# Attention scores from two fp32r parts with two heads in TensorE's row halves, and one ring of PSUM banks for maxima and transposes

### What does this kernel compute?

```python
# A (C is the same without the rotation, with biases)
Q, K = (_rope(Q), _rope(K))
scores = jnp.einsum('bhqd,bhkd->bhqk', Q, K) / jnp.sqrt(jnp.asarray(D_KV, x.dtype))
scores = jnp.where(causal, scores, jnp.asarray(-jnp.inf, scores.dtype))
attn = jax.nn.softmax(scores, axis=-1)
out = jnp.einsum('bhqk,bhkd->bhqd', attn, V)
# B
logf = jax.nn.log_sigmoid((x @ Wf.T + bf).astype(jnp.float32))
c = jnp.cumsum(logf, axis=1).transpose(0, 2, 1)
scores = jnp.einsum('bihd,bjhd->bhij', q, k).astype(jnp.float32) * scale
scores = scores + c[:, :, :, None] - c[:, :, None, :]
p = jax.nn.softmax(scores, axis=-1)
```

### Which lines change?

Queries and keys are split into two parts in rounded fp32 (fp32r, four bytes) and not into three in bf16. Three products of parts are left, 48 rows for a head of 16 (24 for a head of 8) and a few more for gate and maximum. Each head's rows then fit into 64 partitions: two heads of a group lie in partitions 0 to 63, two in 64 to 127. The blocks of pass 1 alternate between the halves; a pair of pass 2 takes one head of each. The mask is added in two bf16 products of 64 rows. The negated maximum is split after the transpose, in two parts and not three. The transposes take their bank from the ring of pass 1, which has three banks in the loop and not two. Without the rotation the parts are taken from PSUM directly.

```diff
-PAIRS = [(0, 0), (0, 1), (0, 2), (1, 0), (1, 1), (2, 0)]
-NP = len(PAIRS)
-PAD = 32
+NP = 3
+HALF = 64
+HALVES = P // HALF
+HPT = GH // HALVES
+PAIR_HEADS = [(0, 2), (1, 3)]
+P1_RING = (0, 1, 7)
...
-                per = CHUNK // n if CHUNK // n != 3 else 2
-                for h0 in range(0, GH, per):
-                    PASS1.append((half, n, h0, per, t, t // 4 == half))
+                per = min(CHUNK // n, HPT)
+                for slot in range(0, HPT, per):
+                    for side in range(HALVES):
+                        PASS1.append((half, n, side, slot, per, t, t // 4 == half))
...
-        p1_bank = lambda i: i % 6 if i < START else (i - START) % 2
+        p1_bank = lambda i: i % 6 if i < START else P1_RING[(i - START) % 3]
...
         def pass1(g, b):
                     for h in range(per):
-                        mm = pe.matmul(bank[:, h, :], aug_q[0:rows1, s, h0 + h, t * P:(t + 1) * P],
-                                       aug_k[0:rows1, s, h0 + h, half * CHUNK:half * CHUNK + n],
+                        mm = pe.matmul(bank[:, h, :], aug_q[r0:r0 + rows1, s, slot + h, t * P:(t + 1) * P],
+                                       aug_k[r0:r0 + rows1, s, slot + h, half * CHUNK:half * CHUNK + n],
                                        start=(h == 0), stop=(h == per - 1 and not masked), skip_group_check=True)
                     if masked:
-                        mm = pe.matmul(bank[:, :, n - P:n], idb[:], mask_q.unsqueeze(1).to_broadcast([P, per, P]),
-                                       start=False, stop=True, skip_group_check=True)
+                        for r in range(HALVES):
+                            later = masks[r0:r0 + HALF, 1, r, r * HALF:P]
+                            mm = pe.matmul(bank[:, :, n - P + r * HALF:n], masks[r0:r0 + HALF, 0, r, :],
+                                           later.unsqueeze(1).to_broadcast([HALF, per, P - r * HALF]),
+                                           start=False, stop=(r == HALVES - 1), skip_group_check=True)
...
         def pass2(g, k, pair):
-                    for a in range(2):
-                        h, bank = 2 * pair + a, 2 + 2 * (i % 2) + a
-                        mm = pe.matmul(ps[:, bank, 0:N], aug_k[0:rows2, s, h, j * P:(j + 1) * P],
-                                       aug_q[0:rows2, s, h, q0:q0 + N], start=True, stop=(j < 4 * c))
-                        if j >= 4 * c:
-                            mm = pe.matmul(ps[:, bank, 0:P], idb[:], mask_k, start=False, stop=True)
+                    bank = 2 + 2 * (i % 2)
+                    for a, h in enumerate(PAIR_HEADS[pair]):
+                        r0, slot = h // HPT * HALF, h % HPT
+                        mm = pe.matmul(ps[:, bank + a, 0:N], aug_k[r0:r0 + rows2, s, slot, j * P:(j + 1) * P],
+                                       aug_q[r0:r0 + rows2, s, slot, q0:q0 + N], start=True, stop=(j < 4 * c))
+                    if j >= 4 * c:
+                        for r in range(HALVES):
+                            for a, h in enumerate(PAIR_HEADS[pair]):
+                                r0 = h // HPT * HALF
+                                mm = pe.matmul(ps[:, bank + a, 0:(r + 1) * HALF], masks[r0:r0 + HALF, 0, r, :],
+                                               masks[r0:r0 + HALF, 2, r, 0:(r + 1) * HALF], start=False, stop=(r == HALVES - 1))
...
-                    settle(dve.tensor_tensor(m[:, 0, 4:, :], m[:, 0, 4:, :], m[:, 1, 4:, :], ALU.max))
-                    settle(dve.tensor_scalar(nm[:], m[:, 0].rearrange("p t h -> p h t"), -1.0, None, ALU.mult))
...
-                    settle(dve.tensor_copy(mparts[:, 0], nm[:]))
-                    settle(dve.tensor_tensor(nres[:], nm[:], mparts[:, 0], ALU.subtract))
-                    settle(dve.tensor_copy(mparts[:, 1], nres[:]))
-                    dve.tensor_tensor(mparts[:, 2], nres[:], mparts[:, 1], ALU.subtract).then_inc(mp_ready, 1)
+                    dve.tensor_tensor(m[:, 0, :, 4:], m[:, 0, :, 4:], m[:, 1, :, 4:], ALU.max).then_inc(mp_ready, 1)
...
-                    dve.tensor_copy(mT[0:96, g % 2, :], psb(MISC, 96, P)).then_inc(mT_ready, 1)
+                    settle(dve.tensor_scalar(mT[:, g % 2, 0], mm, -1.0, None, ALU.mult))
+                    dve.scalar_tensor_tensor(out=mT[:, g % 2, 1], in0=mm, scalar=-1.0, in1=mT[:, g % 2, 0].bitcast(F32),
+                                             op0=ALU.mult, op1=ALU.subtract).then_inc(mT_ready, 1)
...
-                def last_rest(n):
-                    dve.wait_ge(cast2, n + 1)
-                    dve.tensor_tensor(pt[n % 3][:, 2], rem[:, n % 2], pt[n % 3][:, 1], ALU.subtract).then_inc(rem2, 1)
+                def keep_lo(n):
+                    dve.wait_ge(hi_ready, n + 1)
+                    hi, lo = pt[n % 3][:, 0].bitcast(F32), pt[n % 3][:, 1]
+                    src = fsrc[:, n % 2] if rope else ps[:, QK + n % qk_banks, :]
...
+                        ins = dve.tensor_tensor(lo, src, hi, ALU.subtract)
+                    ins.then_inc(lo_ready, 1)
```

More of the change, by code:

```diff
@@ L112, in build @@
         u_sb = sb("u_sb", [P, 2, CHUNK])
[L113 to L117, removed]
+        mx = sb("mx", [P, 2, 2, GH, TILES])
+        mT = sb("mT", [GH * TILES, 2, 2, P], F32R)
         rec = sb("rec", [P, 4, GH])
@@ L139, in build @@
         idb = sb("idb", [P, P], BF16)
-        masks = sb("masks", [P, 2 * P], BF16)
-        mask_q = masks[:, 0:P]
-        mask_k = masks[:, P:2 * P]
+        masks = sb("masks", [P, 3, HALVES, P], BF16)
         onesf = sb("onesf", [P, 2])
@@ L272, in prologue @@
                 rounds = [(c0, min(ROUND, NL - c0)) for c0 in range(0, NL, ROUND)]
[L273 removed]
+                N_SMALL = 20
                 TR = 6
@@ L307, in _ @@
                              (adapter[:], io["adapter"]),
-                             (starts[:], io["starts"].partition_broadcast(LR))]
+                             (starts[:], io["starts"].partition_broadcast(LR)),
+                             (masks[:].rearrange("p a r n -> p (a r n)").bitcast(F32), io["masks"]),
+                             (ones_d, io["fill"])]
                     assert len(small) == N_SMALL
@@ L448, in _ @@
                                     if m == 0:
-                                        act.wait_ge(ld_fc, 48)
-                                        act.activation(masks[:], un[:, 0, :], ACT.Copy).then_inc(id_ready, 1)
+                                        act.wait_ge(ld_fc, 32)
                                     act.activation(wb[:, m, :], wraw[:, m, :], ACT.Copy).then_inc(absd, 1)
@@ L991, in build @@
         START = len(PASS1) + EARLY
-        p1_bank = lambda i: i % 6 if i < START else (i - START) % 2
+        p1_bank = lambda i: i % 6 if i < START else P1_RING[(i - START) % 3]
         def p1_before(i):
-            return max((j for j in range(max(0, i - 8), i) if p1_bank(j) == p1_bank(i)), default=-1) + 1
+            if i >= START:
+                return max(i - 2, START)
+            return max(i - 5, 0)
         def attention(ph, name, d, w, before, ffn, scale=1.0, q_scale=None, rope=False, bias=False, gates=False):
@@ L1005, in attention @@
             M = d + 1
[L1006 to L1009, removed]
+            gate_row = NP * d
+            m_row = gate_row + 2 if gates else gate_row
+            rows1, rows2 = m_row, m_row + 2
             sem = lambda s: ph.sem(f"{name}_{s}")
-            (p_ready, f_ready, r_ready, cos_ready, roped, src_ready, cast1, rem1, cast2, rem2, v_ready, v_kept,
+            (p_ready, f_ready, r_ready, cos_ready, roped, src_ready, hi_ready, lo_ready, v_ready, v_kept,
              z_ready, ones, gact, gdve, gstored) = (
-                sem(s) for s in ("p_ready", "f_ready", "r_ready", "cos_ready", "rope", "src_ready", "cast1", "rem1", "cast2",
-                                 "rem2", "v_ready", "v_kept", "z_ready", "ones", "gact", "gdve", "gstored"))
+                sem(s) for s in ("p_ready", "f_ready", "r_ready", "cos_ready", "rope", "src_ready", "hi_ready", "lo_ready",
+                                 "v_ready", "v_kept", "z_ready", "ones", "gact", "gdve", "gstored"))
             stored = [sem(f"stored{b}") for b in range(3)]
@@ L1022, in attention @@
             vh = v_aug[:, :, 0:heads * M].rearrange("p t (h e) -> p t h e", e=M)
-            n_load = NP + len(RUNS) + (1 if gates else 0)
+            n_load = HALVES * (5 if gates else 4)
             QK, ROT, V, ACC, MISC = 2, 4, 6, 6, 7
+            qk_banks = 2 if rope else 4
             two = lambda a: a.rearrange("p (b n) -> p b n", b=2)
@@ L1044, in attention @@
             g_log, g_min, g_cum = (stage[0:32, i * SEQ:(i + 1) * SEQ] for i in (1, 2, 3))
-            g_rem = g_log
-            last = 2 * SEQ * (SLOTS - 1)
-            g_pt = arena_k[0:32, last:last + 1536].bitcast(BF16).rearrange("p (r n) -> p r n", r=3)
+            g_pt = stage[0:32, 0:2 * SEQ].bitcast(F32R).rearrange("p (r n) -> p r n", r=2)
             def sp(sp):
@@ L1061, in load @@
```

(153 more changed lines are left out.)

88 lines of the change are left out of this document (35 added, 53 removed).

### Where does the old version spend its time?

The page is one execution under the profiler, slowest core; times in us unless marked ns, Lnnn a source line. Parts: engine busy times, 40 slices in busy tenths (PEclk is TensorE's granted clock), DMA queues, the critical chain, the costliest instruction groups (busy, mean ns, idle before and its releaser), DMA issues. The chain is left out here.

```text
span 2189.2 us, 31568 instructions
## 1 busy us (share of the span) xinstructions
PE 1881.5 (86%) x11664; PEld 1031.1 (47%) x11664; DVE 1467.1 (67%) x3002; ACT 1058.1 (48%) x1825; POOL 159.0 (7%) x137
## 2 busy tenths in 40 slices
PE   7677999789999897997776899978999988799777
PEld 5533437434444563436462343743444466343556
DVE  6768836478885457848766783547888545783876
ACT  5333563425666441565343256342566644256534
POOL 0310000000000000004131000000000000000413
PEclk9778999969999997998988799996999999699898
DMA  6037000331110116100013600043110012700001
GB/s 208 26 71 123 3 7 36 89 75 30 18 17 2 41 43 118 17 1 1 6 43 90 107 2 19 23 89 75 32 17 17 2 41 50 120 8 1 0 9 41
DMA packets 48994, 94.17 MB, mean 43 GB/s; under 512 B 9864, under 2 KB 42296, under 8 KB 43384
## 3 DMA queue, kind: packets, MB, share of 16 engines
q1 hardware_dynamic: 48832, 92.07, 19.5%
HBM read 67.70 MB, written 23.56 MB: 42 GB/s over the span
## 5 line engine op out<-in xcount | busy, mean ns | idle before, releaser
L1375 DVE TENSOR_REDUCE mx<-ps 128x1 f32<-128x512 f32 (+3 forms) x1216 | 749.8, 660 | 164.1 <-PE ps L1171 102.1
L1354 ACT ACTIVATE probs<-ps 128x1024 f32<-128x1024 f32 (+3 forms) x768 | 587.4, 810 | 348.6 <-PE ps L1190 247.4
L1167 PE MATMUL ps<-arena_k,arena_q 83*128 83x512 bf16 (+7 forms) x1536 | 477.0, 361 | 68.1 <-DMA arena_k<-parts_scratch 27.9
L1187 PE MATMUL ps<-arena_q,arena_k 99*128 99x512 bf16 (+7 forms) x1536 | 401.7, 331 | 14.9 <-ACT probs L1354 7.4
L1167 PEld LDWEIGHTS ps<-arena_k,arena_q 96*128 96x128 bf16 (+1 forms) x1536 | 140.9, 104 | 434.1 <-DVE mx L1375 312.7
L1206 PE MATMUL ps<-probs,v_aug 128*9 128x512 f32 (+7 forms) x3072 | 322.3, 492 | 0.0
L1187 PEld LDWEIGHTS ps<-arena_q,arena_k 99*128 99x128 bf16 (+1 forms) x1536 | 149.8, 99 | 143.4 <-ACT probs L1354 57.1
L1190 PE MATMUL ps<-masks,idb 128*128 128x128 bf16 x1024 | 202.8, 223 | 0.0
L1171 PE MATMUL ps<-masks,idb 128*128 128x128 bf16 (+2 forms) x704 | 190.4, 270 | 0.0
L672 ACT ACTIVATE sd<-var 128x1 f32<-128x1 f32 x144 | 29.2, 203 | 229.0 <-DVE var L625 229.0
L1405 DVE RECIPROCAL rec<-ps 128x16 f32<-128x16 f32 x64 | 16.1, 251 | 158.0 <-PE ps L1217 158.0
(11 more groups left out here) (179 smaller groups left out, 2933.8 us busy)
## 6 DMA issues: line engine op xcount, KB each, us to landing
parts_scratch<-attn_tok SPq DMA_DIRECT2D x36, 384.0 KB, 3.1
arena_q<-parts_scratch SPq DMA_DIRECT2D x96, 128.0 KB, 7.3
wL_lo<-wlo_scratch SPq DMA_DIRECT2D x4, 2144.0 KB, 7.8
arena_k<-parts_scratch SPq DMA_DIRECT2D x16, 384.0 KB, 6.8
arena_q<-parts_scratch SPq DMA_DIRECT2D x96, 64.0 KB
parts_scratch<-un SPq DMA_DIRECT2D x12, 384.0 KB, 3.0
arena_k<-parts_scratch SPq DMA_DIRECT2D x16, 256.0 KB, 8.6
arena_k<-parts_scratch SPq DMA_DIRECT2D x32, 128.0 KB, 9.7
```

The lines of the kernel that those rows point to most:

```text
L1167: mm = pe.matmul(bank[:, h, :], aug_q[0:rows1, s, h0 + h, t * P:(t + 1) * P], aug_k[0:rows1, s, h0 + h, half * CHUNK:half * CHUNK + n], st ...
L1187: mm = pe.matmul(ps[:, bank, 0:N], aug_k[0:rows2, s, h, j * P:(j + 1) * P], aug_q[0:rows2, s, h, q0:q0 + N], start=True, stop=(j < 4 * c))
L1354: act.activation(probs[:, i % 4, :, 0:N], ps[:, b:b + 2, 0:N], ACT.Exp, scale=scale).then_inc(exp_done, 1)
L1375: dve.tensor_reduce(mx[:, g % 2, half, t, h0:h0 + per], ps[:, p1_bank(i), 0:per * n].rearrange("p (h n) -> p h n", h=per), AX, ALU.max).th ...
```

### What were the times without the change?

| what | before |
|---|---|
| median of three | 2192.03 us |
| profiled execution | 2190.88 us, span 2189.2 us |
| TensorE busy | 1881.5 us (86%) |
| VectorE busy | 1467.1 us (67%) |
| ScalarE busy | 1058.1 us (48%) |
| pass 1 products, busy | 477.0 us, 1,536 of them |
| pass 2 products, busy | 401.7 us, 1,536 of them |
| causal masks, both passes, busy | 393.2 us, 1,728 products |
| maxima on VectorE | 749.8 us, 1,216 of them |

### Faster or slower?

The kernel now needs 20.2% more time.

The changed kernel takes 2635.07 us in the median of four executions (2633.07 to 2641.7), against 2193.05 us of the kernel before on the same chip: a ratio of 1.2024, with a 95% interval of 1.1996 to 1.2051. That is 442 us more. The profiled execution has a span of 2640.0 us. The mean granted clock of the profiled execution is 0.732; it was 0.915.

What follows compares the result with a forecast made beforehand. TensorE was taken to pace the head loop, with VectorE as long after the change; 2192 less 86 (26 full groups), 6 (six last groups) and 20 (projections) gave 2080 us. It predicted 2082 us, range 2035 to 2160.

Steps and rivals of the forecast that it cites:

- a granted clock of 1.00 in the head loop: Full group of the head loop: TensorE sets the pace, 27.07 of 27.50 us busy at granted clock 1.00.
- The way to slower that was named: Head loop: halves don't overlap, a group takes about 29 us, kernel ends near 2,215 us; slower overall had chance 0.11.
- The saving of 3.3 us per full group: Head loop: two equal engines with waits give about 24.2 us, so 3.3 us less in 26 full groups, 86 us.
- 5 to 6 us off TensorE: Each head-loop group: pairing unmasked blocks, and pass 2 fully, takes 5 to 6 us off TensorE, leaving 22, with VectorE as long.
- A window of 27.5 us with 24 activations: Head loop: a 27.50 us stretch with 24 activations was read as about one group's exponentials.
- The 20 us from the projections: Projections: one rounding and one 690 ns subtraction fewer per job, put at 20 us over six segments.

### Why was the prediction wrong?

**The clock was taken as given.** The prediction read a granted clock of 1.00 in the head loop, priced every term at it, and forecast 2,082 us (its terms add up to 2,080 us). It put a fall of the clock at nothing. The main cause of the outcome is that the change lowers it. In attention B, where heads have 8 features, the products went from 83 and 86 rows of the array (32 of them padding) to 26 and 28. TensorE is busy all the time there, yet its granted clock is 0.50, 1.2 GHz, and a group of four heads takes 65.5 us where it took 32.0. The two B loops make up 443 us, against a measured loss of 442 us (2635.1 against 2193.1 us). With 36 rows of padding per half put back, and nothing else, the clock is 1.00, a group takes 30.1 us and the kernel 2180.6 us. With the kernel before stripped of its 32 rows of padding the clock falls to 0.53 in bf16 without any halves, and the kernel takes 2676.0 us.

**A second cost sits in the same rows, and the prediction had no term for it either.** At 32 rows and fewer, products and 64-row masks change places more slowly. At a clock of 0.50 in both, B's first group takes 62.2 us with products of 28 or 32 rows and 46.9 us with 36. With 34 and 36 rows the kernel takes 2301.7 us, with 30 and 32 rows 2618.5 us. Above that step the clock is half restored: it alternates between its two levels. Of the 35.4 us between a group of B without padding (65.5) and with it (30.1), about 15 us are this second cost and about 20 us the clock, an estimate from the first groups of B. Rows held lower the clock by themselves: 34 and 36 rows gave 0.50 to 0.82, 62 and 64 gave 1.00, with nothing else in the products different. Whether the slower change of places lowers it as well stays open: with both heads of a pair in one half, attention C held 1.00 with 48 and 50 rows beside masks of 64, while the kernel before without padding, with 51 and 54 rows beside masks of 128, fell to 0.53; the two also differ in type.

**The way to slower that was named did not happen.** It was that the two halves do not overlap, and it was given 2,215 us. Two products of 512 columns, one of each half, pass in 0.23 us at full clock, and with both heads of a pair put in one half the padded kernel took 113 us more.

**The saving of 3.3 us per full group was too large even at full clock.** The direction was right: with the clock at 1.00 a group takes 30.1 us in B and 30.3 us in C, against 32.0 us, so 1.7 to 1.9 us. Putting down each instruction of TensorE from its start to the next one's, pass 1's products of a C group fell from 8.7 to 6.85 us and pass 2's from 8.1 to 7.25, while the masks, now two per block, rose from 4.7 to 5.6 us. The prediction wanted 5 to 6 us off TensorE, from unmasked blocks in pairs and pass 2 paired throughout. In the trace of the changed kernel 46 of a C group's 96 products start with no other product within 0.03 us. Pass 1 did find partners, though its blocks are dealt one at a time: 12 of its 48 products start beside another of pass 1 and 11 beside one of pass 2. Taking both heads of a pair from one half lengthened the padded group from 30.1 to 33.0 us, about 1.5 us of it in the masks and 1.1 in the products. Dealing pass 1's blocks in twos made a group longer, 31.5 us, with longer waits of VectorE for its blocks.

With the clock restored by padding the kernel took 2180.6 us, 13 us under the one before and not 110. The full groups gave up to 1.9 us each, and the two ways from A's last group to B became 34 us longer than before, 30 of them by the padding.

**The group's length was misread.** A window of 27.5 us with 24 activations was called about one group, but ScalarE's copies are among those 24; a group was 32.0 us. This changed no sign and little else: 5 to 6 us off TensorE's 31.6 us leaves about 26 us, an estimate, and VectorE's work in that group is 26.0 us, so the two would still have come out equal.

**The 20 us from the projections did not come.** From the last exponential of A to the first of B the kernel before took 155.2 and 157.8 us in the two sequences, the changed one 159.3 and 158.5 us; from B to C it was 142.7 and 140.3 us, and is 137.9 and 137.0 us. Together that is 3 us less. The removed operations are gone (between A's last group and B VectorE has 86.8 us of work, and had 93.0), but they did not end the stretch. What did was not isolated by a run.

### What carries over to other kernels?

Padding that computes nothing may be what holds TensorE's clock: before removing rows from a product, look at the granted clock of its stretch, and after, look there first. Where TensorE is fully busy at a granted clock of 0.50, compare the rows of the products with those of a stretch at 1.00. When two heads share the array in halves, keep products and masks on the same side of the step seen here between 32 and 34 rows, and check that partners are issued next to each other.

### What did the runs show of the hardware?

- TensorE busy in 100% of a stretch can stay at 1.2 GHz. In attention B it did so with products of 26 and 28 rows (0.50) and nearly so with 51 and 54 rows in one piece, in bf16 beside masks of 128 rows (0.53), alternated with 34 and 36 rows per half (0.50 to 0.82 by group), and held 1.00 with 62 and 64 rows per half or 83 and 86 rows in one piece. A and C, with 48 to 50 rows per half, held 1.00 once it had risen, but were entered at a lower one: A's first group took 33.1 us at 0.84, where the kernel before had 30.8 us at 1.00. With both heads of a pair in one half, full groups of A and C held 1.00 as well. Padding rows that are zero in the keys and one in the queries add nothing to a score, and still restored the clock in B.
- At 1.2 GHz the last 128-column product of a block holds its 64-row mask back for 0.22 us with 34 rows and for 0.34 us with 26 or 30; its columns alone are 0.11 us. In bf16 a 512-column product holds a 128-row mask back for 0.54 us with 51 rows and for 0.43 us with 83.
- With four more DMAs of 1,152 KB in the queue, ScalarE's wait for the stores of the parts was 41.2 us and not 15.4 us in one approach to B.
